# A two-layer gated cross-attention and mixture-of-experts kernel on 8 cores: the second layer's attention and norms laid out with tokens on partitions, its expert operands split into 16-bit halves

## The chip, the cores and the metric

The kernel runs on all 8 cores of one Trainium2 chip (two dies of four cores, cores 0 to 3 and 4 to 7). Every core runs the same program on its own rotation of the tokens, and no core waits for another. The time is device microseconds of the slowest core. Engines: PE (TensorE), DVE (VectorE), ACT (ScalarE), POOL (GpSimd), SP (SyncE, which issues most DMAs).

## The reference

`x` and the context are 128 sequences of 64 tokens of width 128, so 8192 tokens. Four blocks follow one another:

```python
x = x + tanh(g_xattn[0]) * L0_xattn(layernorm(x), ctx)   # 16 heads, softmax over the query axis
x = x + tanh(g_ffn[0])   * L0_ffn(layernorm(x))          # 8 experts, the 2*8192 best scores of all tokens, + shared
x = x + tanh(g_xattn[1]) * L1_xattn(layernorm(x), ctx)   # delays by correlation
x = x + tanh(g_ffn[1])   * L1_ffn(layernorm(x))          # 32 experts, 4 of 8 groups, 6 of the rest, + shared
```

`L1_xattn` projects the normed tokens and the context, correlates them over the 64 positions of a sequence, takes the mean over heads and positions, which leaves one score for each of 8 delays and each sequence, takes the softmax of these 8 scores, and adds up the value projection shifted by 0 to 7 positions with these weights. The mean over positions makes the scores a product of the *sums* over positions of the projected queries and keys. The shifted sum is a product with one 64x64 matrix per sequence, whose entries depend on the difference of two positions only.

`L1_ffn` computes sigmoid scores of 32 experts, chooses 6 of them with ties by index, and adds `silu(x @ gate) * (x @ up) @ down` weighted by the normalized scores.

## The kernel before, in words

A core computes the first attention for all 8192 tokens (the choice in `L0_ffn` is over all tokens), and everything behind it for its own 1024 tokens (`TO`), as two groups (`GO = 2`) of 512 tokens (`TG`), each of 4 tiles (`TPG`) of 128. Order and waits are written out by hand: each engine has its own list of instructions, and semaphores join them. Between parts stand blocks, at whose end all engines meet in a barrier. The parts are the constants, `attention`, `first_ffn`, `delay_weights` and `second_layer`.

**`first_ffn`** goes through 18 slots, slot n being expert n // 2 (0 is the shared one) for group n % 2. PE runs `w1(n+1)` (12 products of 512 columns, L732) and then `w2(n)` (48 of 128 columns, L748). ACT takes the gelu twice (f32 `HS`, 16-bit `HH`), POOL subtracts the two in two halves (`HL`, L895), and w2 needs each half of `HL`. The second product is laid out with tokens on partitions. The experts' outputs are added with their gates into `XT` (f32, tokens on partitions) by DVE, four `scalar_tensor_tensor` of 128x128 a slot (L1042). The gates come late, from a search over all scores that DVE runs beside the slots. So ACT copies the outputs of slots 2 to 15 into `YS` (L863), and DVE adds them once the gates are there: five slots at n = 14, six at n = 15, the rest at n = 16 in its own order, which nothing else paces but the arrival of `YS`. The last two slots are added from PSUM. Then PE turns `XT` back by products with the identity (`turn_back`, L792) on top of the gated biases (`gated_bias`, L786), and ACT writes `X` (f32, features on partitions).

**`delay_weights`** folds the weight products, norms `X` (`centre` product, square, `mean` product, Ln, Exp, multiply), sums each sequence's 64 positions (L1185), multiplies the sums by the query and key weights, and forms the 8 softmax weights of each of the 16 sequences in a chain of small DVE instructions. They go to DRAM in the row form `WE` (L1124). The block ends when this store has landed.

**`second_layer`** loads the weights back as 64x64 matrices into the diagonal blocks of `CM` (L1313), whose source rows overlap. PE centres `X` (L1337), multiplies the context by `CM` (`aggregate`, L1342), projects that and adds it to the centred `X` in PSUM (L1348). ACT and PE form the variance (L1355), DVE norms and splits the result into halves `e_XH` and `e_XL` of type fp32r. Route products (L1362) give the logits. From there DVE chooses the experts in some 60 small instructions, PE turns the weights, SP stores them to `c_dram` and loads them back broadcast over partitions (`CB`, L1326). Meanwhile PE runs the first 9 of 34 pairs' `up` products (L1388), which POOL gates (L1501). After the weights have arrived, each pair takes POOL's weighting (L1512), ACT's high half (L1461), DVE's low half (L1613) and three `down` products (L1399). Each `up` is 6 and each `down` 3 products of 512 columns.

## Time and profile before

| | us |
|---|---|
| median of 3 runs | 553.87 (552.78 to 556.92) |
| profiled execution, its own time | 555.17 |
| its span on the slowest core, core 4 | 553.4 |
| spans of the 8 cores | 538.7 to 553.4 |
| PE busy on core 4 | 454.1 (82%) |
| DVE, ACT, POOL busy on core 4 | 390.5, 343.7, 341.0 |

Starts are microseconds from the core's first instruction. The median and the profiled execution are different executions. A busy PE is one with an instruction in flight, so its share says little of how dense the work is; the spacing of two starts says it. On core 4, `first_ffn` ends at 413.2, `delay_weights` at 431.3, and the last pair's products at about 550.

### The profile page before, as it was taken

What the parts mean: (1) busy time and instruction counts of PE and PEld (TensorE: products, weight loads), DVE (VectorE), ACT (ScalarE), POOL (GpSimd) and SP (SyncE); (2) the same over time, 40 slices, a digit from 0 to 9 for tenths busy, and PEclk for the clock granted to TensorE, in tenths of its full rate; (3) what the DMA queues carried; (4) which work ended last, traced back from release to release, by engine and by line L of the source; (5) the groups of instructions that cost most, each with busy time, mean ns of one, the idle gap of its engine ahead of it and who ended that gap; (6) DMA issues with size and microseconds to landing.
All of it is one profiled execution on the core that took longest, in us unless ns stands there. A gap on an engine that the chain in (4) does not pass through costs nothing. (4 is left out here: it accounts for less than half of the span.)

```text
span 553.4 us, 15004 instructions; the slowest of 8 cores (538.7 to 553.4 us)
## 1 busy us (share of the span) xinstructions
PE 454.1 (82%) x5876; PEld 293.7 (53%) x5876; DVE 390.5 (71%) x854; ACT 343.7 (62%) x631; POOL 341.0 (62%) x314
## 2 busy tenths in 40 slices
PE   1558999999989889977688989975993778899986
PEld 1223555555555545544345757643671366578864
DVE  5736999888889768886479887886234149357776
ACT  3346788877878667753497989854752336254453
POOL 2115888888878667864177878779630027078871
PEclk9977999999999989998799999986886657688888
DMA  4266665555565664320002111100001000399940
GB/s 110 76 166 197 161 169 163 169 164 158 154 142 148 172 167 122 97 61 2 24 8 71 40 39 40 40 0 1 1 11 31 20 1 1 54 146 173 146 119 19
DMA packets 39526, 49.60 MB, mean 90 GB/s; under 512 B 6184, under 2 KB 28512, under 8 KB 39456
## 3 DMA queue, kind: packets, MB, share of 16 engines
q1 hardware_dynamic: 32544, 42.35, 30.4%
q10 hardware_dynamic: 6912, 6.29, 4.8%
q8 instruction: 47, 0.77, 0.6%
q14 instruction: 23, 0.19, 0.1%
HBM read 39.57 MB, written 9.05 MB: 88 GB/s over the span
## 5 line engine op out<-in xcount | busy, mean ns | idle before, releaser
L895 POOL TENSOR_TENSOR HL<-HS,HH 128x1024 f16<-128x1024 f32 x36 | 85.9, 2387 | 25.7 <-ACT HH L858 24.2
L531 DVE TENSOR_REDUCE mx<-P 128x16 bf16<-128x1024 f32 x64 | 77.4, 1209 | 24.4 <-PE P L268 22.3
L470 POOL TENSOR_TENSOR zh<-ES 128x512 f32<-128x512 f32 x64 | 82.1, 1283 | 10.2 <-ACT ES L405 10.1
L405 ACT ACTIVATE ES<-P 128x1024 f32<-128x1024 f32 x64 | 65.5, 1024 | 9.8 <-PE P L278 9.6
L1512 POOL TENSOR_TENSOR f_ac<-f_au,CB 128x512 f32<-128x512 f32 x32 | 46.6, 1478 | 24.6 <-DMA CB<-c_dram 21.9
L748 PE MATMUL P<-WH,HH 128*128 128x128 f16 x288 | 52.6, 226 | 6.9 <-POOL HL L895 6.2
L856 ACT ACTIVATE HS<-P,WR 128x512 f32<-128x512 f32 x72 | 51.3, 712 | 7.1 <-PE P L732 6.9
L479 POOL TENSOR_TENSOR VV<-v,rz 128x256 f32<-128x256 f32 x64 | 39.7, 621 | 23.7 <-DVE rz L543 21.0
L748 PE MATMUL P<-WH,HL 128*128 128x128 f16 x288 | 52.7, 227 | 0.0
L748 PE MATMUL P<-WL,HH 128*128 128x128 f16 x288 | 52.7, 226 | 0.0
L858 ACT ACTIVATE HH<-P,WR 128x512 f16<-128x512 f32 x72 | 51.7, 718 | 0.0
L268 PE MATMUL P<-QM,KS 96*64 96x256 f16 x512 | 42.5, 289 | 9.9 <-DMA QM<-qk_scratch 5.1
L458 POOL TENSOR_TENSOR x<-xg,x 128x512 f16<-128x512 f32 x16 | 18.6, 1162 | 50.2 <-ACT x L352 48.6
L415 ACT ACTIVATE OH<-P 128x128 f16<-128x128 f32 x64 | 17.5, 274 | 48.7 <-PE P L294 41.9
L278 PE MATMUL P<-mx,w_minus 128*128 128x512 bf16 x128 | 40.4, 399 | 6.6 <-DVE mx L531 6.2
L294 PE MATMUL P<-ES,VV 128*32 128x64 f32 x2048 | 43.2, 225 | 1.1 <-issue 1.0
L1613 DVE TENSOR_TENSOR f_hl<-f_ac,f_hh 128x512 fp32r<-128x512 f32 x32 | 31.6, 1001 | 16.5 <-ACT f_hh L1461 16.3
L537 DVE TENSOR_REDUCE zz<-zh 128x16 f32<-128x512 f32 x64 | 42.9, 670 | 0.0
L268 PEld LDWEIGHTS P<-QM,KS 96*64 96x64 f16 x512 | 24.3, 113 | 33.4 <-issue 22.0
L1453 ACT ACTIVATE f_silu<-P 128x512 f32<-128x512 f32 x34 | 20.3, 598 | 34.2 <-PE P L1388 30.7
L294 PEld LDWEIGHTS P<-ES,VV 128*32 128x32 f32 x2048 | 32.5, 111 | 8.8 <-issue 2.0
L748 PEld LDWEIGHTS P<-WH,HH 128*128 128x128 f16 x288 | 30.0, 104 | 9.7 <-issue 7.8
(332 smaller groups left out, 1374.1 us busy)
## 6 DMA issues: line engine op xcount, KB each, us to landing
qk_scratch<-qk SPq DMA_DIRECT2D x32, 256.0 KB, 4.0
CB<-c_dram SPq DMA_DIRECT2D x32, 256.0 KB, 12.1
QM<-qk_scratch SPq DMA_DIRECT2D x192, 32.0 KB
KS<-qk_scratch ACTq DMA_DIRECT2D x48, 128.0 KB
WR<-in_experts SPq DMA_DIRECT2D x9, 514.5 KB, 4.1
xg<-in_xT SPq DMA_DIRECT2D x16, 256.0 KB, 4.5
cg<-in_ctxT SPq DMA_DIRECT2D x16, 256.0 KB, 4.7
WR<-in_experts SPq DMA_DIRECT2D x8, 384.0 KB, 4.0
```

What stands on the lines that cost most here:

```text
L268: last = nc.tensor.matmul(S[n % 2][64 * hh:64 * hh + 64, u, 256 * half:256 * half + 256], KS[:, p, g, c0:c0 + 64], QM[:, p, g, :, c0:c0 + 64],
L278: last = nc.tensor.matmul(S[n % 2][:, u, :].rearrange("p (h l) -> p h l", l=L), W["minus"][:], mx[:, n % 2, HB * u:HB * u + HB].unsqueeze( ...
L294: last = nc.tensor.matmul(BO[b][32 * jq:32 * jq + 32, L * u:L * u + L], VV[:, b, u, jq, hg:hg + 2].rearrange("p g e d -> p (g e d)"), ES[: ...
L405: nc.scalar.activation(ES[:, n % ERING], s, ACT.Exp, scale=DH ** -0.5 / WSCALE ** 2).then_inc(exped, 1)
L470: nc.gpsimd.tensor_tensor(zh[:, n % ZRING], e[:, :, 0:L // 2], e[:, :, L // 2:L], ALU.add).then_inc(halved, 1)
L531: nc.vector.tensor_reduce(mx[:, n % 2], S[n % 2].rearrange("p u (h l) -> p (u h) l", l=L), AX.X, ALU.max).then_inc(maxed, 1)
L537: nc.vector.tensor_reduce(zz[:, b], zh[:, n % ZRING], AX.X, ALU.add).then_inc(summed, 1)
L748: last = nc.tensor.matmul(BY[u][:, cols], h[:, u, c, cols], a[:, w, wc], start=(c == 0 and j == 0 and k == 0), stop=(c == FC - 1 and k == ...
L856: nc.scalar.activation(HS[:, u, c, :], P[:, c, :], ACT.Gelu_apprx_tanh, bias=bias).then_inc(gelu_done, 1)
L858: nc.scalar.activation(HH[:, u, c, :], P[:, c, :], ACT.Gelu_apprx_tanh, bias=bias).then_inc(act_hi, 1)
L895: nc.gpsimd.tensor_tensor(HL[:, n % 2, hs], HS[:, n % 2, hs], HH[:, n % 2, hs], ALU.subtract).then_inc(low_done, 1)
L1512: nc.gpsimd.tensor_tensor(ac[:, n % RC, :], au[:, n % RA, :], CB[:, m % RB, k % CQ, :], ALU.mult).then_inc(weighted, 1)
```

## The change

- `first_ffn` no longer turns `XT` back: `XT` stays as the residual, tokens on partitions. The gated biases are computed in that layout, as two products for each of 8 tiles, and DVE adds them to `XT` between the additions of n = 14 and those of n = 15. The shared bias is a row that is loaded and scaled. The last two slots' additions are followed by `bn_stats` of each tile.
- `delay_weights` and `second_layer` become one block. The norm's scale comes from these statistics; the sums over positions come from 8 products of `XT` with `RM`, 16 columns wide, which holds the scales at the place of each tile's two sequences. The centring is folded into the query weights, the query bias into a held term, and the columns of the weights are reversed so that the 8 weights are written by two instructions.
- The context (loaded transposed, positions reversed) is multiplied by value and output weights before the shifted sum, with the bias as a product of one row, 16 products of 128 columns. ACT copies the result. After the shifted sum, DVE adds it to `XT`, takes statistics again, norms each tile, and PE turns it. ACT writes the 16-bit high half and DVE the low one. The route products are three of 16-bit operands. `X` with features on partitions is made later, by 8 transposes in the place of `project`.
- `CM` is loaded by four DMAs as before, two issued by SP and two by ACT.
- `WFH`, `WFL`, `e_XH`, `e_XL`, `f_hh`, `f_hl` are 16-bit floats instead of fp32r.

```diff
@@ first_ffn, PE @@
             def gated_bias():
                 pe.wait_ge(gates_out, GO)
-                pe.wait_ge(b2_loaded, 16)
+                pe.wait_ge(b2_loaded, 32)
+                pe.wait_ge(b2_made, 1)
                 for b in range(GO):
-                    nc.tensor.matmul(P[:, 6 + b, :], b2[:], gt[:, group(b)], start=True, stop=False,
-                                     skip_group_check=True)
+                    for j in range(TPG):
+                        at = TG * b + 128 * j
+                        out = P[:, 6 + b, 128 * j:128 * j + 128]
+                        nc.tensor.matmul(out, gt[:, at:at + 128], b2[:], start=True, stop=False, ...)
+                        last = nc.tensor.matmul(out, W["one_row"][0:1, 0:128], b2_shared[:], start=False, stop=True, ...)
+                    last.then_inc(bias_done, 1)
-            for b in range(GO):
-                turn_back(b)
@@ first_ffn, ACT @@
-            for b in range(GO):
-                act.wait_ge(x_turned, b + 1)
-                nc.scalar.activation(X[:, group(b)], P[:, 6 + b, :], ACT.Identity, bias=b2_shared[:]).then_inc(x_out, 1)
@@ first_ffn, DVE @@
+            def add_bias(b):
+                dve.wait_ge(bias_done, b + 1)
+                half = XT[:, TPG * b:TPG * b + TPG].rearrange("p j d -> p (j d)")
+                nc.vector.tensor_tensor(half, P[:, 6 + b, :], half, ALU.add).then_inc(biased, 1)
+                if n == TURN + 3:
+                    dve.wait_ge(added, TPG * (GO + 5))
+                    for b in range(GO):
+                        add_bias(b)
+                    dve.wait_ge(biased, GO)
                 for m in AHEAD.get(n, ()):
                     add(m)
@@ second_layer, SP @@
+            nc.sync.dma_start(ctxR[:], ins["ctxRT"]).then_inc(side_loaded, 16)
...
+            sp.wait_ge(chain, 8)
+            nc.sync.dma_start(we_dram, WE[:]).then_inc(we_stored, 16)
+            sp.wait_ge(we_stored, 16)
             for j in range(GO):
-                for u in range(2):
...
+                nc.sync.dma_start(CM[0:64, TPG * j:TPG * j + TPG, 0:64], toeplitz(j, 0)).then_inc(loaded[j], 16)
@@ second_layer, PE @@
-            for j in range(GO):
-                centre(j)
-            for j in range(GO):
-                aggregate(j)
-            for j in range(GO):
-                centre_sums(j)
-            var_of(0)
+            fold()
+            sums()
+            multiply()
+            project_ctx()
+            aggregate(0)
+            aggregate(1)
+            turn_normed(0)
             route(0)
-            var_of(1)
             up(0)
+            turn_normed(1)
             up(1)
             route(1)
@@ second_layer, ACT @@
+            act.wait_ge(chain, 5)
+            nc.scalar.activation(corr[:], corr[:], ACT.Exp, accum_out=total[:]).then_inc(exped2, 1)
+            copy_ctx(0)
+            copy_ctx(1)
+            act.wait_ge(we_stored, 16)
+            act.wait_ge(prepared, PREPARED + 1)
             for j in range(GO):
-                aggregated(j)
...
+                nc.scalar.dma_start(CM[64:128, TPG * j:TPG * j + TPG, 64:128], toeplitz(j, 1)).then_inc(loaded[j], 16)
+            root(0)
+            high_x(0)
+            root(1)
+            exps(0)
+            high_x(1)
+            exps(1)
@@ second_layer, DVE @@
-            for j in range(GO):
-                norm(j)
+            spread_x2()
+            prepare()
+            nc.vector.memset(CM[:].rearrange(all_tiles), 0.0).then_inc(prepared, 1)
+            delays()
+            attend(0)
+            see(0)
+            moments(0)
+            attend(1)
+            norm(0)
+            see(1)
+            low_x(0)
+            moments(1)
+            norm(1)
+            low_x(1)
@@ program @@
-        WFH = sb("WFH", [128, PAIRS, 3 * 128], F32R)
-        WFL = sb("WFL", [128, PAIRS, 3 * 128], F32R)
+        WFH = sb("WFH", [128, PAIRS, 3 * 128], F16)
+        WFL = sb("WFL", [128, PAIRS, 3 * 128], F16)
```

Three places in the order of the instructions matter below. The first is DVE in `first_ffn`, behind the copies of the turned gates: the additions into `XT` from `YS`, written in full for the first slots. Before:

```order
537 L1027 COPY gt<-P 8x512
538 L1042 SCALAR_TENSOR_TENSOR XT<-YS,gates,XT 128x128 [waits added,y_out]
539 L1042 SCALAR_TENSOR_TENSOR XT<-YS,gates,XT 128x128 [waits added] x3
540 L1042 SCALAR_TENSOR_TENSOR XT<-YS,gates,XT 128x128 [waits added,y_out]
541 L1042 SCALAR_TENSOR_TENSOR XT<-YS,gates,XT 128x128 [waits added] x3
```

Of the change, the end of the fifth slot's additions and what follows:

```order
546 L1046 SCALAR_TENSOR_TENSOR XT<-YS,gates,XT 128x128 [waits added,y_out]
547 L1046 SCALAR_TENSOR_TENSOR XT<-YS,gates,XT 128x128 [waits added] x3
548 L1024 TENSOR_TENSOR XT<-P,XT 128x512 [waits bias_done,added]
549 L1024 TENSOR_TENSOR XT<-P,XT 128x512 [waits bias_done]
550 L1046 SCALAR_TENSOR_TENSOR XT<-YS,gates,XT 128x128 [waits added,y_out,biased]
551 L1046 SCALAR_TENSOR_TENSOR XT<-YS,gates,XT 128x128 [waits added] x3
```

Before, the additions of 14 slots stood behind one another with no wait for PE; now those of five slots do, then DVE waits for PE's `gated_bias`, and those of nine slots stand behind that.

The second place is PE from the first product of the delay weights on. Before:

```order
3129 L1153 MATMUL P<-v_wq1T,sx 16x128 [waits d_summed]
3130 L1154 MATMUL P<-v_wk1T,w_ctx_sums 16x128
3131 L1114 UNCONDITIONAL_BRANCH
3132 L1333 UNCONDITIONAL_BRANCH [waits barrier_Pool_Activation_PE_DVE_SP_release]
3133 L1337 MATMUL P<-X,w_centre 128x512 x2
3134 L1342 MATMUL P<-CM,cn 128x128 [waits e_loaded0]
3135 L1342 MATMUL P<-CM,cn 128x128 x3
3136 L1342 MATMUL P<-CM,cn 128x128 [waits e_loaded1]
```

Of the change, with the pattern of two products repeated eight times:

```order
3139 L1226 MATMUL P<-RM,XT 128x16 [waits d_rstd]
3140 L1226 MATMUL P<-RM,XT 128x16 x7
3141 L1233 MATMUL P<-cwq,sx 16x128 [waits d_rstd,d_sums_out]
3142 L1241 MATMUL P<-wvo,ctxR 128x128 [waits d_prepared,e_ctx_loaded]
3143 L1243 MATMUL P<-bvo,w_one_row 128x128
...
3158 L1251 MATMUL P<-cv,CM 128x128 [waits e_cv_out,e_loaded0]
3159 L1251 MATMUL P<-cv,CM 128x128 x3
3160 L1251 MATMUL P<-cv,CM 128x128 [waits e_cv_out,e_loaded1]
```

The barrier and the two centring products of 512 columns are gone; sixteen products of 128 columns stand in front of the shifted sum.

The third place is ACT in the same stretch. Before:

```order
573 L1174 ACTIVATE corr,d_total<-corr 16x8 [waits d_exped]
574 L1114 UNCONDITIONAL_BRANCH
575 L1427 UNCONDITIONAL_BRANCH [waits barrier_Pool_Activation_PE_DVE_SP_release]
576 L1468 ACT_TABLE_LOAD
577 L1431 ACTIVATE ag<-P 128x512 [waits e_agg] x2
578 L1435 ACTIVATE e_sq<-P 128x512 [waits e_centred] x2
```

Of the change:

```order
573 L1399 ACTIVATE corr,d_total<-corr 16x8 [waits d_chain]
574 L1346 ACTIVATE cv<-P 128x512 [waits e_cv] x2
575 L1405 DMA CM<-we_dram 64x4x64 [waits d_prepared,d_stored]
576 L1405 DMA CM<-we_dram 64x4x64
577 L1352 ACTIVATE rs<-gap,w_eps 128x4 [waits e_stats]
578 L1355 ACTIVATE rs<-rs 128x4 [waits e_log]
```

The two loads that ACT now issues stand behind the copies of the projected context.

## Rows read from the trace of the kernel before

**Rows 1.** Spans and granted clock, as a share of full, of cores 1 and 4.
```profile
core 1: 550.7 us, clock 0.934
...
core 4: 553.4 us, clock 0.888
```

**Rows 2.** Chain of waits of core 4: start us, us, what.
```profile
470.40 14.30 issue
...
505.56 1.58 PE P L1388 x6
```

**Rows 3.** Timeline, core 4's DVE: start, us, op, tiles, shapes, count, [idle before <-releaser].
```profile
368.55 11.62 DVE L1042 SCALAR_TENSOR_TENSOR XT<-YS,gates,XT 128x128 f32<-128x128 f32 x44
...
410.01 1.13 DVE L1042 SCALAR_TENSOR_TENSOR XT<-P,gates,XT 128x128 f32<-128x128 f32 x4 [2.22 <-PE P L748]
```

**Rows 4.** Timeline of core 4's POOL in the same stretch.
```profile
365.15 2.12 POOL L895 TENSOR_TENSOR HL<-HS,HH 128x1024 f16<-128x1024 f32 x1
371.06 15.26 POOL L895 TENSOR_TENSOR HL<-HS,HH 128x1024 f16<-128x1024 f32 x3 [3.79 <-ACT HH L858]
```

**Rows 5.** Timeline of PE: w2 waiting on cores 4 and 1; biases, turning on core 4.
```profile
382.30 0.27 PE L748 MATMUL P<-WH,HH 128*128 128x128 f16 x1 [6.22 <-POOL HL L895]
...
388.99 0.26 PE L748 MATMUL P<-WH,HH 128*128 128x128 f16 x1 [6.42 <-POOL HL L895]
...
388.38 2.39 PE L786 MATMUL P<-gt,b_rows 8*128 8x512 f32 x4
...
409.80 2.38 PE L792 MATMUL P<-w_ident,XT 128*128 128x128 f32 x16
```

**Rows 6.** Timeline of core 4, from `delay_weights`' first instruction to the shifted sum.
```profile
413.17 1.28 ACT L1158 ACT_TABLE_LOAD   x1 [0.27 <-PEq L595]
...
413.77 0.91 DVE L1195 MEMSET CM<- 128x1024 f32 x1 [0.16 <-issue]
...
425.76 0.28 DVE L1216 SCALAR_TENSOR_TENSOR qs<-v_L_xattn_bq,P 16x128 f32<-16x128 f32 x1 [1.13 <-PE P L1154]
...
429.55 0.33 SPq L1124 DMA_DIRECT2D we_dram<-WE  x1
...
431.31 2.65 SPq L1313 DMA_DIRECT2D CM<-we_dram  x4
...
434.90 3.04 PE L1342 MATMUL P<-CM,cn 128*128 128x128 f32 x16
```

**Rows 7.** DMA issues on core 4: tiles, queue, count, KB each, median us to landing.
```profile
CM<-we_dram SPq DMA_DIRECT2D x4, 64.0 KB, 2.6
...
biasB<-_e_score_correction_bias SPq DMA_DIRECT2D x1, 16.0 KB, 3.7
```

**Rows 8.** Timeline to the logits: PE of core 0, then ACT of core 4.
```profile
429.93 2.22 PE L1342 MATMUL P<-CM,cn 128*128 128x128 f32 x16
...
441.68 0.97 PE L1362 MATMUL P<-gw,e_xn 128*128 128x32 f32 x8
...
452.44 0.28 ACT L1446 ACTIVATE r_exp<-P 128x128 f32<-128x128 f32 x1 [4.07 <-PE P L1362]
```

**Rows 9.** By line: count, ns min/median/max; statistics (core 4), weight loads (core 1).
```profile
L553 DVE BATCH_NORM_STATS2 STATS<-P x64: 276/290/301, 56.8 to 265.3; 128x6 f32<-128x128 f32 x64
...
L1388 PEld LDWEIGHTS P<-e_XH,WFH x68: 186/188/330, 447.5 to 530.1; 128*128 128x128 f32 x68
...
L732 PEld LDWEIGHTS P<-XH,WH x72: 96/98/181, 284.9 to 406.2; 128*128 128x128 f16 x72
```

**Rows 10.** Core 1: chain of waits in the expert loop; timeline of PE in `first_ffn`.
```profile
525.63 1.39 PE P L1388 x6
...
401.38 0.38 PE L732 MATMUL P<-XH,WL 128*128 128x512 f16 x1
401.59 0.38 PE L732 MATMUL P<-XL,WH 128*128 128x512 f16 x1
```

**Rows 11.** Stretch of core 4: us, busy (count) of PE, PEld, DVE, ACT, POOL, clock, DMA, GB/s.
```profile
446.00:454.00 8.00, 6.40 (x21) 4.77 (x20) 2.37 (x6) 3.03 (x5) 1.28 (x1) 0.63 0.00 0
```

511 lines of the change are left out of this document (264 added, 247 removed).

## The prediction

> **What bounds the kernel now.** I read the spans first: the slowest core is core 4 with 553.4 us, and core 1, on the other die, is 2.7 behind it [rows 1]. Both must gain, or the other sets the time. The profiled execution's own time is 555.17, so 1.77 lie around the span, and it stands 0.2% above the median of 553.87. The sum below is made on core 4's span and taken off either.
>
> Then the chain of waits of core 4, from its end backward. From 488 to 532 the expert loop runs at PE's pace: six up products take 1.58, 0.263 each [rows 2]. In front of it is a wait of 14.3 for the stored and reloaded expert weights [rows 2]. These depend on the routing, and that on the logits, whose last ACT instruction starts at 452.44 [rows 8]. So whatever makes the logits come sooner moves all that follows, some 100 us, by the same amount. The chain shows the block from 431 on only; what lies ahead is read from the timelines. There, 21.7 us pass from the start of `delay_weights` at 413.17 to the first shifted sum at 434.90 [rows 6], and 17.5 from that to the last logits' ACT instruction.
>
> Last, the timelines in `first_ffn`, since the change moves DVE's additions there. DVE runs 44 of them back to back for 11.62 us, 0.264 each [rows 3]. POOL's subtraction, 2.12 alone, starts at 371.06 in this burst, and three of them last 15.26: the first is held 15.26 - 3 x 2.12 = 8.9 us [rows 4]. PE waits 6.22 for it (6.42 on core 1), up to 382.30, two us behind the end of the burst at 380.17 [rows 3 to 5]. So this burst is on the path of every slot that follows.
>
> **The change, part by part.**
>
> *The burst is cut.* DVE now stops after 5 slots' additions, 20 x 0.264 = 5.3 us after 368.7, at 374.1, and waits for PE's biases. POOL gets in at 374.1 and finishes the half at 376.2, where it finished it at 382.2: **6.0 to 6.2 us earlier**, and PE's wait was 6.22, so all of it is returned.
>
> *The biases.* 4 records of 2.39 become 16 products of 128 columns in f32, two records each. The turning back has 16 such records in 2.38 - so 0.14 from one to the next [rows 5] - hence 32 x 0.14 = 4.5, **+2.1** on PE, in front of w2 of slot 14, with nothing to cover it. The two added 512-column additions of DVE, under 0.8 each, lie beside PE's w2.
>
> *The second burst.* Behind the biases stand 36 additions, of which 32 are ready at once: 8.4 us. I put it from 386.4 to 394.9 (PE: w2 of slot 13 done at 378, w1 3.5, biases 4.5). POOL's halves of slot 15 are done by 386.7; of slots 16 and 17 four remain, 8.5 us, to 403.4. Then half a w2, 1.6: PE ends its last slot at 405.1 to 405.8, against 409.9. If one half of slot 15 is caught as well, 2.1 later. I take **-4.2** for the three parts together, from -2 to -6.
>
> *The tail of the block.* From PE's last product at 409.9 to 413.17 are 3.3 us: four additions 1.13, turning, ACT's copies, barrier. Now: four additions of 0.28 and four statistics (0.29 each [rows 9]), each waiting for the other, and the barrier, 2.8. **-0.5.**
>
> *The delay weights and the shifted sum's operands.* Counted from the block's start. ACT: table load 1.28 [rows 6], three small activations and a copy, 2.3. PE: 8 products of 16 columns; the nearest rows are the route products, 8 records in 0.97 [rows 8], so 0.24 to 0.4 a product: done at 4 to 5.5. But DVE gets to the sums only after the side loads and the clearing of `CM`: the third DMA is issued 1.1 in and lands 3.7 later [rows 7], at 4.8; then two casts 0.5 and the clearing 0.91 [rows 6], 6.3. Copy, product, and at 7.1 the chain begins. It took 425.76 to 429.55, 3.8 [rows 6]; it loses two joins, one scaling and 13 of 15 copies, and comes to 2.4: 9.5. From the issue of the store to the loads were 1.76; without the barrier 1.5: 11.0. Here PE has been at 16 products of 128 columns, 32 records, since 7.1: at 0.14 to 0.19 a record (16 took 3.04 in the shifted sum [rows 6]) until 11.6 to 13.2. ACT copies the second group 0.6 later and only then issues its two loads; the first lands 2.6 after its issue [rows 7], at **14.8 to 16.4**. I take 15.4, against 21.7: **-6.3.** So the projection that was to be ahead is itself the last wait, by 1 to 2 us, since ACT's loads queue behind its copies.
>
> *From the shifted sum to the logits.* Before, 17.5 on core 4, and 441.68 + 1.0 - 429.93 = 12.7 on core 0 [rows 8], whose clock was up. Now: 4 products 1.2; addition 0.7; four statistics 1.0; six tiny instructions 0.9; Ln and Exp 0.5; four norms 1.0; last transpose 0.5; ACT 0.6; DVE 0.7; 12 route products of 16 bits 1.2: 8.3. Then PE does an up (1.6, or 2.6 at the lower clock), four transposes 1.2, another up, and the second route, 1.0; ACT's and DVE's halves lie beside the up. In all 15 to 16.5. Core 4 gains 1 to 2.5, core 0 would lose 2 to 3. The clock here was 0.63 of full over 446 to 454 [rows 11], that is partly at the lower of its levels, so PE's part is not shorter for being smaller. I take **-1.0** for the slow cores, from -2.5 to +2.
>
> *The 16-bit halves.* The expert loop's products: at core 4's clock, 0.263 in fp32r [rows 2]. That is the time for 512 columns, and nothing is left to take: **0**. On core 1, at full clock, 1.39 for six, 0.232 each, where 16-bit products start 0.21 apart [rows 10]; the weight load is 0.188 against 0.098 [rows 9]. Over 306 products 0.017 each would be 5 us, if PE set core 1's pace throughout; it does so for a part of the loop only, and I take 1.5 there. The Trainium skill (TensorE: Matmul & The Clock Gate, Weight-path perf modes) says that fast weight load is on for 128 weights of a type other than FP32 and measured about two times; by that rule alone the 5 us would be due on every core, and the rows of core 4 speak against it, those of core 1 for it. DVE's and POOL's subtractions keep an f32 input; I cost them at nothing, bounded by -1 and +1.
>
> *Moved off the path:* eight transposes and two copies for `X` lie in the 14.3 us wait for the expert weights [rows 2]. If that cover shrank they would cost 2.5.
>
> **Sum on core 4:** -4.2 - 0.5 - 6.3 - 1.0 = **-12.0**. Core 1: the same to 1 us, -1.5 in the loop. 555.17 becomes 543.2, and the median 553.87 - 12.0 = **541.9**.
>
> **The rivals.**
>
> *POOL was not held by the burst as such, or gets none of it back.* If POOL can enter after any single addition, 0.3 us, then something else held it, and cutting the burst returns nothing: +2.1 - 0.5 - 6.3 - 1.0 = -5.7, **548.2**. Against it stands the row: POOL was held 8.9 us through some 34 additions [rows 3, 4]. The Trainium skill (SBUF — State Buffer, "SBUF: two separate sides") says that the port pair shared by DVE and GpSimd is locked by whichever starts first, for the whole of one instruction; taken alone it makes this case, and the trace shows a hold of many. Chance 0.10.
>
> *The second burst catches slot 15 too, or the norm's chain is longer than I count* (its steps of one tenth of a us are many): +2 to +4 on the forecast, **544 to 546**. For it: many small waits in a row. Against: each step has a near row. Chance 0.20.
>
> *Halves pay in full,* because all cores have their clock up: -5 in the loop, **537**. Chance 0.07.
>
> *Slower: PE stays at its lower level into the loop.* PE has less dense work ahead of the loop now, f32 transposes and small products. At 1.2 GHz a product of 512 columns is 0.43 instead of 0.26. 222 products stand in the loop; from 106 of them on (106 x 0.165 = 17.5) the kernel is slower by over 1%; all of them would give 541.9 + 36 = **578**. Against it: nine ups in a row precede the loop as before, and the clock had risen by then. Chance 0.03.
>
> *The change doesn't do what it says:* the operands' halves change no time at core 4's clock. That is in the sum already.
>
> **How the numbers follow.** The forecast's own case has 0.60, 538.5 to 545. The range takes in the second rival and nearly the first, and a part of the third: **536.5 to 548**, leaving out about 0.15. 1% is 5.5 us, about what a measurement of this kernel can tell. Faster by over 1% (under 548.3): 0.60 + 0.20 + 0.07 + about half of 0.10, less tails, 0.90. Same 0.06, slower 0.04.
>
> **What would show it.** POOL's subtractions at some 2.1 each through DVE's first additions, and PE's wait of 6.2 gone; a second burst of 32 additions with POOL held beside it; the shifted sum 15.4 after the block's start, released by ACT's load; logits 15 to 16.5 later; product spacing 0.263 on a core at 0.81. It is wrong if PE's wait only moves to the second burst in full, if the sum of the chain from the statistics to the logits exceeds 18, or if DVE's or POOL's halves in the loop take another time than before.

## The result, and the profile after

The changed kernel takes **548.82 us** (median of 7 runs, 544.78 to 550.41), the kernel before 554.13 (7 runs, 552.78 to 559.73). The ratio is 0.9897, with a 95% interval from 0.987 to 0.9925: some 5.3 to 5.7 us less. Forecast were 541.9 and a range from 536.5 to 548.0, so the gain is less than half of the 12.0 forecast, and the time lies just above the range. It is faster by about the 1% that the forecast named as the bound. In a few executions of every kernel the cores of a die run at a lower clock and take longer; the ratios leave these out, the medians don't.

The profiled execution took 550.41 itself. These are the spans of its cores (core, us from first to last instruction, mean granted clock as a share of full):

```profile
core 4: 535.3 us, clock 0.917
...
core 7: 548.7 us, clock 0.906
```

Core 4, which was the slowest with 553.4 [rows 1], is now at 535.3, and core 7 sets the time. So one core's difference says little, and the comparison has to go by stage over all cores. I read five starts on each core: DVE's second copy of the gates, the first instruction of the block behind `first_ffn`, the first product of the shifted sum, the last logits' activation, and POOL's first weighting in the expert loop. The last point is DVE's last `f_out`. Medians over 8 cores, in us:

```
                                       before   after   difference   forecast (core 4)
gates copied -> block begins             43.1    40.3      -2.8        -4.7 (-4.2 and -0.5)
block begins -> shifted sum              20.8    21.4      +0.6        -6.3
shifted sum -> logits                    15.8    13.9      -1.9        -1.0
logits -> first weighted pair            31.2    31.2       0.0         0.0
first weighted pair -> last f_out        64.2    60.6      -3.6         0.0
gates copied -> last f_out              174.0   167.3      -6.7       -12.0
core 4 alone, the whole                 182.1   165.4     -16.7
```

The medians of stages need not add up to that of the whole. The one stage that missed by far is the second. The time is that of the slowest core, so it need not fall by the 6.7 of the medians. In the profiled executions core 4 set it before, with its gates copied at 368.0 and 182.1 from there, and core 7 sets it now, with gates at 376.0 and 169.4 from there. When the gates come lies ahead of the change; no run separates it.

**First layer.** The timeline of core 7 (start, us, engine, line, operation, tiles, shapes, count, in brackets the idle time ahead and who ended it); first DVE, then POOL:

```profile
376.84 5.32 DVE L1046 SCALAR_TENSOR_TENSOR XT<-YS,gates,XT 128x128 f32<-128x128 f32 x20
390.48 0.69 DVE L1024 TENSOR_TENSOR XT<-P,XT 128x512 f32<-128x512 f32 x1 [8.32 <-PE P L789]
...
394.24 8.51 DVE L1046 SCALAR_TENSOR_TENSOR XT<-YS,gates,XT 128x128 f32<-128x128 f32 x32
404.10 7.20 DVE L1046 SCALAR_TENSOR_TENSOR XT<-YS,gates,XT 128x128 f32<-128x128 f32 x4 [1.35 <-ACT YS L858]
411.22 0.34 DVE L1046 SCALAR_TENSOR_TENSOR XT<-P,gates,XT 128x128 f32<-128x128 f32 x1
...
379.15 9.18 POOL L887 TENSOR_TENSOR HL<-HS,HH 128x1024 f16<-128x1024 f32 x3 [3.78 <-ACT HH L853]
...
401.41 9.74 POOL L887 TENSOR_TENSOR HL<-HS,HH 128x1024 f16<-128x1024 f32 x4 [6.96 <-ACT HH L853]
```

The first burst is 20 additions in 5.32, as worked out, and POOL's three subtractions take 9.18 instead of 15.26 [rows 4]. What PE waits for POOL from here to the end of the layer, 6.2 on core 4 before, is 1.3 on core 7 and at most 2.2 on the others (waits of PE: line, releaser, us in total, times, longest):

```profile
PE P L745 <- POOL HL L887: 1.3, 3, 0.6
```

The last four additions of the second burst are the new thing: 7.20 instead of 1.1, beside POOL's four subtractions. Each of the four lasts about as long as one of POOL's subtractions, 2.2. So the additions of slot 16 begin only at 411.22, together with those of slot 17, and the eight additions and eight statistics stand behind one another at the end, 4.7 us and the barrier, where 2.8 were worked out for four of each with it. Counted from PE's last product, which comes 3.3 earlier behind the gates than before (medians over the cores, 36.9 against 40.2), the block begins 3.4 later, against 2.8 before (3.2 on core 4).

**Delay stage.** The timeline of core 7, PE, ACT and the queues, from the sums to the shifted sum:

```profile
418.33 3.60 PE L1226 MATMUL P<-RM,XT 128*128 128x16 f32 x16 [0.58 <-ACT RM L1394]
...
422.74 0.80 PE L1241 MATMUL P<-wvo,ctxR 128*128 128x128 f32 x2
...
423.46 0.79 PE L1243 MATMUL P<-bvo,w_one_row 1*128 1x128 f32 x2
...
424.18 0.50 PEld L1241 LDWEIGHTS P<-wvo,ctxR 128*128 128x128 f32 x2 [0.23 <-issue]
...
425.13 0.33 SPq L1190 DMA_DIRECT2D we_dram<-WE  x1
...
426.53 1.32 SPq L1193 DMA_DIRECT2D CM<-we_dram  x2
...
433.59 0.79 PE L1243 MATMUL P<-bvo,w_one_row 1*128 1x128 f32 x2
434.42 0.60 ACT L1346 ACTIVATE cv<-P 128x512 f32<-128x512 f32 x1 [5.19 <-PE P L1243]
434.48 1.31 ACTq L1405 DMA_DIRECT2D CM<-we_dram  x2
437.35 1.35 PEld L1251 LDWEIGHTS P<-cv,CM 128*128 128x128 f32 x6 [3.27 <-DMA CM<-we_dram]
```

The chain of small DVE instructions does what was forecast: `WE` is on its way 8.9 after the block's start at 416.20, where 9.5 had been worked out. SP issues its two loads at 10.3. But the 16 products of the projection start 0.72 apart, from 422.74 to 434.3, 11.6 in all. ACT's loads follow only then and land 2.9 later: 21.1 after the block's start.

The granted clock over that stretch (stretch, us, PE busy and count, clock, DMA share, GB/s) is at the lower of the two levels, 0.50 or 1.2 GHz:

```profile
412.00:416.00 4.00, 0.79 (x15) 0.62 (x12) 3.70 (x14) 0.00 (x0) 0.00 (x0) 1.00 0.01 4
416.00:418.00 2.00, 1.51 (x8) 0.79 (x8) 0.80 (x5) 1.75 (x3) 0.68 (x6) 0.98 0.37 94
418.00:420.00 2.00, 1.67 (x8) 1.67 (x9) 1.51 (x7) 0.54 (x3) 0.00 (x0) 0.50 0.56 189
...
425.00:430.00 5.00, 5.00 (x15) 0.50 0.18 28
430.00:435.00 5.00, 4.38 (x13) 0.50 0.00 0
```

The first three rows list PEld, DVE, ACT and POOL behind PE. Ahead of the fall PE had been all but idle, with 0.79 busy in the four us from 412.

**Expert loop.** Here is the granted clock on cores 4 and 1 before, and on core 1 after, in the same form:

```profile
495.00:505.00 10.00, 10.00 (x40) 0.81 1.00 159
...
495.00:505.00 10.00, 9.47 (x39) 1.00 1.06 239
...
495.00:505.00 10.00, 9.39 (x43) 1.00 1.02 218
```

Before, cores 4 to 7 ran their loop at 0.81 and took 65.3 to 66.7 for it, and cores 0 to 3 at full clock, 62.2 to 63.1. After, all eight cores were at full clock for most of it and took 59.4 to 61.7; on cores 1, 3, 5 and 7 the first ten us ran at 0.60 to 0.87.

### The profile page after: what moved, and what is told of

Same layout as the page of the kernel before. It is cut to its first block and busy times, and to the rows that moved or that the text cites. A ratio compares the mean times of both kernels' runs of the same rounds, so it can differ in the third digit from the quotient of the medians.

```text
span 548.7 us, 15148 instructions; the slowest of 8 cores (530.9 to 548.7 us)
## 1 busy us (share of the span) xinstructions
PE 444.3 (81%) x5934; PEld 263.0 (48%) x5934; DVE 401.5 (73%) x877; ACT 336.3 (61%) x629; POOL 331.8 (60%) x318
## 5 line engine op out<-in xcount | busy, mean ns | idle before, releaser
L887 POOL TENSOR_TENSOR HL<-HS,HH 128x1024 f16<-128x1024 f32 x36 | 81.0, 2256 | 26.1 <-ACT HH L853 24.9
L745 PE MATMUL P<-WH,HH 128*128 128x128 f16 x288 | 51.4, 223 | 2.0 <-POOL HL L887 1.3
L266 PE MATMUL P<-QM,KS 96*64 96x256 f16 x512 | 43.1, 292 | 12.2 <-DMA QM<-qk_scratch 8.6
L745 PE MATMUL P<-WL,HH 128*128 128x128 f16 x288 | 51.4, 223 | 0.0
L745 PE MATMUL P<-WH,HL 128*128 128x128 f16 x288 | 51.3, 223 | 0.0
L292 PE MATMUL P<-ES,VV 128*32 128x64 f32 x2048 | 44.3, 229 | 2.5 <-issue 2.4
L1637 DVE TENSOR_TENSOR f_hl<-f_ac,f_hh 128x512 f16<-128x512 f32 x32 | 34.4, 1092 | 14.0 <-ACT f_hh L1379 13.7
L1431 POOL TENSOR_TENSOR f_au<-f_silu,f_up 128x512 f32<-128x512 f32 x9 | 11.3, 1276 | 37.4 <-ACT f_up L1384 37.1
```

The source lines that it names most:

```text
L266: last = nc.tensor.matmul(S[n % 2][64 * hh:64 * hh + 64, u, 256 * half:256 * half + 256], KS[:, p, g, c0:c0 + 64], QM[:, p, g, :, c0:c0 + 64],
L292: last = nc.tensor.matmul(BO[b][32 * jq:32 * jq + 32, L * u:L * u + L], VV[:, b, u, jq, hg:hg + 2].rearrange("p g e d -> p (g e d)"), ES[: ...
L745: last = nc.tensor.matmul(BY[u][:, cols], h[:, u, c, cols], a[:, w, wc], start=(c == 0 and j == 0 and k == 0), stop=(c == FC - 1 and k == ...
L887: nc.gpsimd.tensor_tensor(HL[:, n % 2, hs], HS[:, n % 2, hs], HH[:, n % 2, hs], ALU.subtract).then_inc(low_done, 1)
L1637: nc.vector.tensor_tensor(hl[:, n % RH, :], product(n), hh[:, n % RH, :], ALU.subtract).then_inc(lo, 1)
```

## The experiments

Twelve kernels ran. For each, the stages of its trace are given as medians over the cores, in the terms of the table above. In the changed kernel they are 40.3, 21.4 and 13.9, and 548.8 in all. Kernels that ran together share their runs of the kernel before, whose median lay between 554 and 557; so ratios compare better than times.

### The projection

**e1_no_bias_rows.**

```diff
-    nc.tensor.matmul(out, ctxR[:, at:at + 128], wvo[:], start=True, stop=False, ...)
-    last = nc.tensor.matmul(out, W["one_row"][0:1, 0:128], bvo[:], start=False, stop=True, ...)
+    last = nc.tensor.matmul(out, ctxR[:, at:at + 128], wvo[:], start=True, stop=True, ...)
```

> The changed kernel without the eight products of contraction length one that add the bias to the projected context (the bias is left out of the result). Theory A, the projection's products set the start of the shifted sum: in the changed kernel 16 products start 0.72 apart, 11.6 in all, at a granted clock of 0.50; without half of them PE is done 5.8 earlier, the shifted sum starts some 15.4 instead of 21.1 after the block's start, and the kernel takes 548.8 - 5.7 = 543. Rival B, the length-one products are only half as dear as they look because the others grow when they stand alone (weight load not hidden): 2 to 3 less, 546. Rival C, the delay chain and its loads are last anyway and PE merely fills the wait: the shifted sum stays within 1 of 21.1 and the time within 1 of 548.8.

Measured: 541.53, ratio 0.9742 (0.969 to 0.9795). The shifted sum starts 13.8 after the block's start. The projection was the last wait, and rival C falls. But the step is larger than half of the products: eight take 3.4, not 5.8. This is core 7's line (operation, count, ns min/median/max, first and last start):

```profile
L1241 PE MATMUL P<-wvo,ctxR x16: 274/421/582, 419.9 to 423.0; 128*128 128x128 f32 x16
```

Two records make a product, and the products stand 0.42 apart at a granted clock of 0.50. The same product with a bias row behind it took 1.44 for the two. So a bias row of contraction length one, between two such products, cost 1.02, more than twice a full product.

**e9_bias_full_height.**

```diff
-    last = nc.tensor.matmul(out, W["one_row"][0:1, 0:128], bvo[:], start=False, stop=True, ...)
+    last = nc.tensor.matmul(out, W["ident"][:], bvo[:], start=False, stop=True, ...)
```

> The changed kernel with its eight bias products kept, but each of contraction length 128 (the identity as weights, the bias on all 128 partitions as the moving side) instead of length one; same result. At a granted clock of 0.50 a pair of context and bias product took 1.44 in the changed kernel, a context product alone 0.42 once the bias rows were left out, so the bias row cost 1.02. Theory F, the change of the weights' height between 128 rows and one row keeps a weight load from running beside the product before it: here all 16 products start 0.42 to 0.44 apart, the projection takes 6.9 instead of 11.6, the shifted sum starts some 16.4 after the block's start, 548.8 - 4.7 = 544. Theory G, the second product waits because it accumulates where the first has just written: 0.72 a product stays, and 548.8.

Measured: 544.42, ratio 0.9799 (0.9746 to 0.9851); the shifted sum 14.9 after the block's start. Timeline of core 7's PE:

```profile
420.58 0.63 PE L1243 MATMUL P<-bvo,w_ident 128*128 128x128 f32 x2
421.01 0.64 PE L1241 MATMUL P<-wvo,ctxR 128*128 128x128 f32 x2
...
424.15 0.39 PE L1243 MATMUL P<-bvo,w_ident 128*128 128x128 f32 x2
424.37 0.39 PE L1241 MATMUL P<-wvo,ctxR 128*128 128x128 f32 x2
```

All 16 products are there (two records each), each pair still accumulates in one place, and they start 0.43 apart. So G falls, and what cost the time is the change between weights of 128 rows and of one row, as theory F has it; that a weight load is kept from running beside a product is its explanation, and no run tests it apart. In the trace of the changed kernel this is the idle time that stands at each weight load, 0.23 "issue" on L1241. From 423.5 on the products stand 0.22 apart, half of that. This is the clock's level, which rose in the middle of the projection, so that it took 5.3 in all and not the 6.9 expected. The next run is on it.

**e3_filled.**

```diff
+            filler(16)                       # behind first_ffn's last w2: P[:, 0] <- WFH x WFH, 512 columns
...
             def sums():
+                filler(3)
                 for j in range(GO * TPG):
+                    filler(1)
...
             def multiply():
+                filler(2)
```

> The changed kernel with products of 512 columns in 16 bits put where PE idles or runs narrow products: 16 behind the first layer's last product, 3 ahead of the sums, one ahead of each of the eight sum products, 2 ahead of the multiplication; their result is read by nobody. Theory A (the projection's price is the clock's level: 0.72 a product at 1.2 GHz): the granted clock stays at 1.00 up to the projection, the 16 products start 0.36 apart, 5.8 in all, and the shifted sum comes 5 to 6 earlier: 543 to 544. Rival D (the price belongs to the form, 128 columns in f32 with a weight load each time, whatever the clock): the spacing stays at 0.72 with the granted clock at 1.00, and the fillers cost 0 to 2: 549 to 551. If the granted clock falls to 0.50 all the same, it tells neither.

Measured: 546.82, ratio 0.9847 (0.9797 to 0.9897); the shifted sum after 18.0. The PE timeline and the clock of core 7:

```profile
417.27 0.48 PE L1263 MATMUL P<-bvo,w_one_row 1*128 1x128 f32 x2
417.69 0.49 PE L1261 MATMUL P<-wvo,ctxR 128*128 128x128 f32 x2
418.11 0.48 PE L1263 MATMUL P<-bvo,w_one_row 1*128 1x128 f32 x2
...
422.03 0.79 PE L1263 MATMUL P<-bvo,w_one_row 1*128 1x128 f32 x2
422.75 0.80 PE L1261 MATMUL P<-wvo,ctxR 128*128 128x128 f32 x2
...
418.00:420.00 2.00, 2.00 (x12) 1.00 0.03 8
420.00:422.00 2.00, 2.00 (x8) 0.66 0.02 4
422.00:424.00 2.00, 2.00 (x7) 0.50 0.37 66
```

The same products start 0.42 apart at full clock and 0.72 apart after it has fallen, in one kernel and within 5 us. The fillers kept the clock up to the projection, but not through it, although PE had an instruction in flight all the time. That the price goes with the clock is theory A, though it put 0.36 for the 0.42; it missed the fall, and its 543 to 544 did not come. Rival D falls. The time can't be told from the changed kernel's, whose interval overlaps.

**e2_sp_loads.**

```diff
-                nc.sync.dma_start(CM[0:64, ..., 0:64], toeplitz(j, 0)).then_inc(loaded[j], 16)
+                for u in range(2):
+                    rows = slice(64 * u, 64 * u + 64)
+                    nc.sync.dma_start(CM[rows, ..., rows], toeplitz(j, u)).then_inc(loaded[j], 16)
```

ACT's two loads are gone in return.

> The changed kernel with all four loads of the shifted weights issued by SP, none by ACT behind its two copies. Theory A (the projection is last, and behind it ACT's copy, the issue and the landing of ACT's loads, in series): the loads land near 13.5 after the block's start, the shifted sum starts behind PE's last projection product and one copy, 18.9 after the start instead of 21.1: 546.6. If the queue on ACT were the whole of the delay (rival C: the projection is not last), the shifted sum would start near 14 and the time be 541 to 542. If the loads would be slower on one queue (four in a row, each issue 0.66), the gain shrinks by at most 1.3.

Measured: 547.37, ratio 0.9845 (0.9797 to 0.9894). The shifted sum starts 18.5 after the block's start and waits for no load: PE goes to it straight from the projection. So of the 21.4, ACT's copies and queue behind the projection are 2.9, and what is left ends with PE's projection. The time alone can't be told from the changed kernel's, whose interval overlaps.

**e4_bias_by_dve** keeps the result and drops the bias rows: the fold gives the bias on all partitions, and DVE adds it on the way out of PSUM.

```diff
-                nc.scalar.activation(cv[:, ...].rearrange(all_tiles), BCV[b], ACT.Copy).then_inc(cv_out, 1)
+                nc.vector.tensor_tensor(cv[:, ...], BCV[b].rearrange("p (t d) -> p t d", t=TPG),
+                                        bvo[:].unsqueeze(1).to_broadcast([128, TPG, 128]), ALU.add).then_inc(cv_out, 1)
```

> The changed kernel with the same result by another way: the bias stands on all partitions (one fold product of 128 rows instead of one) and DVE adds it while it moves the projection out of PSUM, in place of ACT's two copies, so that the eight length-one products are gone and ACT issues its two loads as soon as the store has landed. Theory A: PE ends the projection 5.8 earlier, DVE's addition takes 0.7, ACT's loads land near 13.2, and the shifted sum starts 13.3 to 14 after the block's start instead of 21.1: 548.8 - 7.5 = 541.3. Rival C (the delay chain is last): 548. Rival E (what is gained ahead is given back in the wait for the expert weights, since the loads of that stage are spread over the queues the same way): the shifted sum comes 7.5 earlier, the loop does not: 545 or more.

Measured: **542.0** (538.94 to 542.99), ratio 0.9745 (0.9699 to 0.979), the shifted sum after 13.4. The interval lies wholly below that of the changed kernel. Theory A's numbers came, but for PE's projection, which ends 8.0 earlier and not 5.8: 8.0 us less up to the shifted sum, and 6.8 less by the medians. Core 7 now waits for both queues' loads alike, 2.8 behind their issue:

```profile
425.42 1.48 SPq L1193 DMA_DIRECT2D CM<-we_dram  x2
425.43 1.31 ACTq L1396 DMA_DIRECT2D CM<-we_dram  x2
428.25 2.91 PEld L1249 LDWEIGHTS P<-cv,CM 128*128 128x128 f32 x14 [3.14 <-DMA CM<-we_dram]
```

### The first layer's end

**e5_one_burst.**

```diff
-                if n == TURN + 3:
-                    dve.wait_ge(added, TPG * (GO + 5))
-                    add_bias(0), add_bias(1)
                 for m in AHEAD.get(n, ()):
                     add(m)
+                if n == TURN + 4:
+                    dve.wait_ge(added, TPG * LATE)
+                    add_bias(0), add_bias(1)
```

> The changed kernel with DVE's pause undone: the biases are added behind all additions of the stored slots, so DVE runs its additions from 376.8 on without a stop, as in the kernel before (some 44 in a row, then those whose slots come later); the biases are still PE's 16 narrow products. Theory A (the length of the run of additions is what holds POOL): POOL's three subtractions take some 15 instead of 9.2, PE waits some 6 longer for the half of slot 13, and the second burst is short; from the start of the burst to the start of the second layer's block 42 to 45 instead of 39.5, so 551 to 554. Rival: the hold is only moved by the pause, since the second burst holds POOL as long as the first would have: 39 to 40, and 548.8.

Measured: 554.44, ratio 1.0002 (0.9972 to 1.0032). The block begins 44.9 after the gates, 4.6 later than in the changed kernel. DVE and POOL of core 7:

```profile
372.42 11.62 DVE L1046 SCALAR_TENSOR_TENSOR XT<-YS,gates,XT 128x128 f32<-128x128 f32 x44
...
374.86 15.33 POOL L887 TENSOR_TENSOR HL<-HS,HH 128x1024 f16<-128x1024 f32 x3 [3.92 <-ACT HH L853]
...
PE P L745 <- POOL HL L887: 6.6, 2, 5.8
```

These are the rows of before again [rows 3, 4]. So the pause is worth 4.6 us of the stage and, by the two ratios, some 5.8 of the time, as much as the change gained in the whole. Theory A is right, and without the pause nothing is left of the gain: what the change saves elsewhere it also loses elsewhere.

**e6_paced.**

```diff
+                if n in AHEAD:                       # n = 13, 14, 15, 16: 4, 4, 3, 3 slots' additions
+                    dve.wait_ge(low_done, 2 * n + 2)
```

The biases stand between the second group and the third.

> The changed kernel with DVE's additions of the stored slots paced by POOL: four groups of 16, 16, 12 and 12 additions, each started when POOL has finished the second half of a slot (13, 14, 15 and 16), the biases between the second and the third. In the changed kernel the last four additions took 7.2 (core 7) to 9 (core 4), next to four subtractions of POOL in 9.7 to 11.2 where four alone take 8.5, and the last two slots' additions and statistics, 4.7, stood behind PE's end. Theory A (DVE and POOL hold each other in turn, and the two slow slots of 12 each are that): the slots come 6.3 to 9 apart, 35 to 37 from the start of the burst to the start of the block instead of 39.5, and the time is 545 to 546. Rival: the slots' spacing there is PE's biases and ACT's work, not the hold; then 39 to 40 and 548 to 549. If a group waits too long for POOL and DVE is late at the end, 550.

Measured: 551.47, ratio 0.9938 (0.9911 to 0.9964); the block begins 43.1 after the gates, 2.8 later than in the changed kernel. My theory fell. PE's waits for POOL are down to 1.0, and its last product is done 7.6 before the block begins, yet DVE is late:

```profile
374.70 4.29 DVE L1047 SCALAR_TENSOR_TENSOR XT<-YS,gates,XT 128x128 f32<-128x128 f32 x16 [4.48 <-POOL HL L888]
383.10 9.74 DVE L1047 SCALAR_TENSOR_TENSOR XT<-YS,gates,XT 128x128 f32<-128x128 f32 x16 [4.11 <-POOL HL L888]
...
394.20 13.35 DVE L1047 SCALAR_TENSOR_TENSOR XT<-YS,gates,XT 128x128 f32<-128x128 f32 x24
```

Sixteen additions take 4.29 when no subtraction is under way at their start, and 9.74 when three follow one another: three of the sixteen then last 2.1 to 2.2 each. Giving way to POOL once does not help, since DVE is then the one that is held. Of what was expected, the case of a DVE that is late at the end, 550, comes nearest.

**e10_nine_rows** (on e4).

```diff
-        gt = sb("gt", [E0, TO], F32);  b2 = sb("b2_rows", [E0, D], F32);  b2_shared = sb("b2_shared", [1, D], F32)
+        gt = sb("gt", [E0 + 1, TO], F32);  b2 = sb("b2_rows", [E0 + 1, D], F32)
...
-                        nc.tensor.matmul(out, gt[:, at:at + 128], b2[:], start=True, stop=False, ...)
-                        last = nc.tensor.matmul(out, W["one_row"][0:1, 0:128], b2_shared[:], start=False, stop=True, ...)
+                        last = nc.tensor.matmul(out, gt[:, at:at + 128], b2[:], start=True, stop=True, ...)
```

> The version with the bias of the second layer's projection added by DVE (542.0 where it was timed), and in the first layer's biases one product of nine rows for each tile instead of two products of eight rows and of one: the gates' tile has a ninth column that holds the factor of the shared expert, so its bias row stands with the experts' rows, and DVE scales no row. Same result. In the changed kernel these 16 products took 4.9 on PE (388.3 to 393.2) at full clock, 0.30 each. Theory A (PE's biases are on the path of the first layer's last slots, the +2.1 of the forecast): 8 products of 0.27 to 0.30 take 2.2 to 2.4, and from the copy of the gates to the start of the second layer's block pass 37.8 instead of 40.3: 539.5. Rival P (DVE's additions and POOL's subtractions exclude each other, and their sum sets the end of the layer whatever PE does): the slots end where they did, 40.3, and 542.

Measured: 544.87, ratio 0.9761 (0.9704 to 0.9819), which can't be told from e4's. The block begins 40.4 after the gates, as before it. Core 7's biases took 2.05 instead of 4.9, so DVE's second burst began 15.5 behind the gates, not 18.2. But POOL and PE show where it went:

```profile
385.21 15.26 POOL L883 TENSOR_TENSOR HL<-HS,HH 128x1024 f16<-128x1024 f32 x4 [2.05 <-ACT HH L849]
...
PE P L743 <- POOL HL L883: 5.1, 2, 4.5
```

POOL is ready for slot 16 before the burst is over and is held: its first subtraction lasts 9.01, to just behind the last addition, and the other three 2.1 each. PE waits 4.5, and its last product comes 37.7 behind the gates, where it was 36.9. The slack was handed on to the hold.

**e13_fewer_additions** (on e10; the outputs of stored slots 12 to 15 are left out but for one column).

```diff
+                    w = 1 if LATE - 4 <= n < LATE else D
-                    nc.vector.scalar_tensor_tensor(out=XT[:, j, :], in0=y, scalar=gate, in1=XT[:, j, :], ...)
+                    nc.vector.scalar_tensor_tensor(out=XT[:, j, 0:w], in0=y, scalar=gate, in1=XT[:, j, 0:w], ...)
```

> The version with biases of nine rows, and of its 36 additions in the second burst the last 16 (of the stored slots 12 to 15) cut to one column each; so most of the gated outputs of these four slots are left out. In the version with nine rows PE's biases were 2.5 shorter, and yet the second layer's block began 40.4 after the copy of the gates, as in the changed kernel: there POOL's four last subtractions took 15.26 instead of 9.74 and PE waited 4.5 for the first. Theory Q (DVE's second burst holds POOL until it ends, so that what PE gains is handed over to the hold; it is the length of the additions that sets the end): without 16 x 0.264 = 4.2 of them POOL's four subtractions take 9 to 10, PE's wait of 4.5 is gone, and the block begins 35 to 36.5 after the gates; 4 to 5 less than the version with nine rows, 538 to 540. Rival R (ACT's activations and POOL's own four times 2.12 set the last slots, the additions only fill their gaps): 39.5 to 40.4, and 542 to 544.

Measured: 538.06, ratio 0.9712 (0.9671 to 0.9754); the block begins 38.3 after the gates. It lies between the two theories: 2.1 gained, of 4.2 us of additions taken away.

```profile
385.45 17.93 DVE L1041 SCALAR_TENSOR_TENSOR XT<-YS,gates,XT 128x128 f32<-128x128 f32 x36
...
390.72 11.07 POOL L883 TENSOR_TENSOR HL<-HS,HH 128x1024 f16<-128x1024 f32 x4 [2.05 <-ACT HH L849]
```

Narrower stretches of the same timeline show POOL's first subtraction of the four and DVE's first short addition:

```profile
390.72 4.81 POOL L883 TENSOR_TENSOR HL<-HS,HH 128x1024 f16<-128x1024 f32 x1 [2.05 <-ACT HH L849]
...
393.46 2.08 DVE L1041 SCALAR_TENSOR_TENSOR XT<-YS,gates,XT 128x1 f32<-128x1 f32 x1
```

POOL's subtraction is released by ACT at 390.72 and lasts 4.81, so it is held for 2.7, to 393.4: that is when the 20 long additions end. From there one short addition passes for each of POOL's subtractions, four in all, and the last twelve run when POOL is done at 401.8; DVE is through at 403.3. PE's last product comes 4.2 earlier than in e10 (33.5 behind the gates, medians), which is all that theory Q counted on. But half of that is lost again behind it: the eight last additions and statistics begin only at 403.3, and the block 4.8 after PE's last product, where e10 had 2.7.

### The halves, and the clock

**e7_before_16bit** is the kernel before with only the types changed.

```diff
-F32R = mybir.dt.float32r
+F32R = mybir.dt.float16          # WFH, WFL, e_XH, e_XL, f_hh, f_hl
```

> The kernel before with only the halves of the second layer's experts, of its inputs and of its intermediate results in 16-bit floats instead of fp32r, all else as it was. The forecast: 0 at a granted clock of 0.81 in the loop and 1.5 less on a core at full clock, so 552.5 to 555 against some 555. Rival H, the halves pay wherever the clock is full: 0.232 - 0.216 = 0.016 for each of 306 products, 5 less, 550. Rival I, the loop's pace is set by the ring of POOL, ACT and DVE for most of its steps, and DVE's subtraction with a 16-bit operand takes some 0.1 longer each: 0 to +3.

Measured: 551.18, ratio 0.9943 (0.9916 to 0.997), some 3.2 us less. The loop takes 59.5 to 63.6, median 61.2, against 64.2. So the halves without the new layout give most of the loop's -3.6, though a part of both differences is the loop's clock, since four cores of the one profile of before stood at 0.81 and none here. The forecast's 0 fails, and rival H is right in kind.

The clock divides this. In all profiles with 16-bit halves the loop ran on 8 of 104 cores at 0.81, and took 64.5 to 65.9 there, against 65.3 to 66.7 for the four such cores before: 0.7 less by the medians. At full clock it is 60.6 against 62.75 for the medians of after and before, 2.2 less. This is a loop of e10 at 0.81, with the same 40 products in 10 us as core 4 before:

```profile
495.00:505.00 10.00, 10.00 (x40) 0.81 1.05 207
```

So "nothing is left to take at 0.81" was nearly right, and wrong was to take core 4's level for the kernel's. The level seems to go with the chip and not with the halves: all eight loops stand in the three kernels profiled on one chip (e10 to e12) and none of the other known chips' profiles has one, and there the kernel before shows it too, as its cores' mean clock over a whole execution goes down to 0.880 on that chip and never under 0.907 on the three others (45 executions, those that the ratios use). On which chip the profile of before was taken is not on record.

**e11_filled_more** (on e4) puts unread products wherever PE idles up to the first route products, those of e3 and the ones below; **e12_combined** is e10 and e11 together.

```diff
             project_ctx()
+            filler(10)
             aggregate(0)
             aggregate(1)
+            filler2(8)
             turn_normed(0)
+            filler2(3)
             route(0)
```

> The version with the bias added by DVE, and besides it products of 512 columns in 16 bits that nobody reads wherever PE idles from the end of the first layer to the first route products: 16 behind the first layer's last product, 3 before the sums, one before each sum product, 2 before the multiplication, 10 after the projection, 8 behind the shifted sum, 3 before the route products. Theory A (the granted clock is at 0.50 from the block's start to the expert stage because PE's work is thin there, and every narrow f32 product costs twice): 8 projection products 0.27 apart at full clock, the shifted sum's 0.27 instead of 0.43, the transposes and route products at half of their time; from the block's start to the shifted sum 12.5 to 13 instead of 13.3, from the shifted sum to the logits 12.7 instead of 13.9 (what core 0 of the kernel before took at full clock): 540 to 540.5. Rival: the clock falls all the same while the narrow products run, or the fillers stand in front of work that is ready: 542 to 543.

> Both of the last two changes together on the version with the bias added by DVE. If each gives what its theory A says and they don't meet (one lies before the block's start, the other behind it): 542.0 - 2.5 - 1.7 = 537.8; if neither: 542.

Measured: 541.22, ratio 0.9764 (0.9708 to 0.982), and 542.16, ratio 0.9786 (0.9705 to 0.9868); neither can be told from e4. The stages moved as said in part: the projection's 8 products 0.24 apart on a full clock, and from the shifted sum to the logits 11.8 instead of 14.2, but from gates to block 41.4 instead of 40.4. In e11's profile four cores ran their loop at 0.81 and took 64.5 to 65.6, over 3 more than e4's 61.4, which is more than the 2.4 that was gained ahead. If the fillers cause that is not shown: two cores did so in e10 without them.

## Why the prediction was wrong

**The step that failed is the projection's price inside the -6.3.** I costed 32 records at 0.14 to 0.19, 4.5 to 6.1, and measured were 0.36, 11.6. The runs split the difference. One part is the clock: the rows I took the price from are at 0.81 (turning back [rows 5], 0.134 a record) and at 0.50 for the first half and 0.81 for the second (shifted sum [rows 6], 0.213 and then 0.134), and the projection runs at 0.50 throughout. So the mean of 0.19 hid the very price of 0.21, which would have given 6.8. At that level the narrow products cost 0.43 instead of 0.22 (e9). The other is the form: weights of 128 rows and of one row in turn cost 0.72 against 0.43 at the lower level, 4.7 for the 16, which no row of before showed, since no two such products alternate there. I had the place right, "the projection that was to be ahead is itself the last wait", and the order behind it, ACT's copy and ACT's queue (e2). But it was late by 8 us (e4), not by 1 to 2. A row that warned stood in the profile: from the sums to the shifted sum core 4's PE was all but idle before, too, and its clock 0.50. The clock in [rows 11] I used only for the stage behind. Core 4 before, in the form of the windows above:

```profile
425.00:431.00 6.00, 0.72 (x4) 0.50 0.01 1
```

The Trainium skill (TensorE: Matmul & The Clock Gate, What's actually happening) says that the lower clock is the default and activity lifts it. The trace agrees: 0.98 over 416 to 418, 0.50 from 418 on, after four nearly idle us. But it also fell where PE had an instruction in flight in all of the three us ahead: behind 420 in e3 and behind 390 on core 7 of the changed kernel, each time in the narrow f32 products. I had set the rival of the clock on the loop alone, and not on the stage whose dense work the change takes away.

**The halves, 0.** Measured is -3.0 of the loop and 3.2 us of the time (e7), by the mechanism that I gave a chance of 0.07 and expected on core 1 alone. Against before's four cores at full clock e7's loop is 1.6 shorter (61.2 and 62.8); how the rest of the 3.2 comes about is not shown. The term was mis-sized because I made the sum on core 4, one of the four at 0.81. In front of the loop it was no typical core either: from gates to the shifted sum it took 66.9 and core 5 68.2, where the other six took 62.9 to 64.5.

**The burst, -4.2, and the tail, -0.5.** On core 4 the stage went from 45.2 to 40.4, the -4.7 almost exactly; over all cores it is -2.8. The agreement on core 4 is luck: its stage was 2 us longer than that of six cores before, PE's last product came 5.0 earlier where 4.2 had been worked out, and the tail misses there too. The cut of the first burst is right in its numbers, 20 additions in 5.3, the half at once, the long wait gone, and e5 shows that it carries the gain. The tail is +0.6 and not -0.5 by the medians (3.4 against 2.8), since slot 16's additions stand behind those of slot 15, which POOL held for 6 us. The +2.1 for the biases is 1.5 on core 0 and 2.5 on core 7 by itself (3.9 and 4.9 against 2.39 [rows 5]). On core 7 the clock also fell to 0.50 in them and stayed there into w2:

```profile
391.00:397.00 6.00, 6.00 (x46) 0.50 0.00 0
```

But taking half of these products away gave nothing (e10), so the term wasn't on the path.

**From the shifted sum to the logits, -1.0** is -1.9 in the median: 13.5 to 14.0 on every core, where I said 15 to 16.5. My own terms come to 13.7 with an up of 1.6 and to 15.7 with 2.6, so the range was added up too high. The gain is larger where the core was slow, and core 0 lost about 1, where I said 2 to 3. **Logits to loop, 0,** is right; the eight transposes are covered.

**Rivals.** "POOL not held by the burst" would have given 548.2, which is within 1 us of the result, and it is refuted: POOL's three subtractions fell by 6.1, and of PE's wait 0.9 to 2.2 are left, in pieces of at most 0.9. The result is near that number for another reason. "The second burst catches slot 15 too" happened in part, but to the DVE, not to POOL. PE was below full clock only in the first ten us of the loop, on four cores (0.60 to 0.87); three cores of e7 were, too, so the new layout is not needed for it.

## What to carry to other kernels

Price a moved instruction at the clock that its new place will have, not at that of the row it is read from: work that is thinned out lowers the clock for what stays, and small f32 products then cost twice. Look for alternating shapes of weights; a bias added by a product of one row between products of 128 rows cost more than a full product, and an addition on the way out of PSUM cost 0.1 over the copy. Where two engines exclude each other, moving one's string can free the other (the pause, 4.6 us) or hand the wait back (e6, e10), and less work on one side came through by half (e13); so follow both engines to the end of the stage. And make the sum on each core that could be the slowest, not on the one that was.

## What the runs showed of the hardware

- f32 products of 128x128 by 128 columns, one behind another: 0.22 apart at a granted clock of 1.00, 0.43 at 0.50. With weights of 128 rows and of one row in turn: 0.42 and 0.72. With weights of eight rows and of one row in turn, 0.23 apart at full clock in the biases of core 7, so that change costs nothing; at 0.50 they are 0.43 apart, which is no loss either.
- Additions of DVE that follow one another without a gap hold a subtraction of POOL until the last of them: 9.01 instead of 2.1 for the first of four beside DVE's 36 additions (e10), and in e13 to 393.4, where the long additions ended. POOL's subtractions in a row hold DVE otherwise: one addition passes for each, and lasts 2.2. The Trainium skill (SBUF — State Buffer, "SBUF: two separate sides") puts the lock at one instruction; the second case is like that, and in the first the hold went over some 26 additions.
- The loop's clock is one of two cases, 0.81 for nearly the whole loop of a core or 1.00 for most of it, worth 4 us with the 16-bit halves and 3 before. In e10's profile cores 0 and 1 were at 0.81 and cores 2 and 3, of the same die, at 1.00 for most of it.
